# The low parts of the decay masks made by ScalarE, head by head, in place of one GpSimd operation over all heads

### What is the reference?

```python
x = x + mamba2(layernorm(layernorm(x)), ...)      # per head: h = h * exp(dt*A) + dt * x B^T ; y = C h
x = x + cross_attention(layernorm(x), ctx, ctx, adj, mask, ...)
x = x + feed_forward(layernorm(x), ...)

def step(h, inputs):
    dtk, xk, Bk, Ck = inputs
    decay = jnp.exp(dtk * A)
    h = h * decay[:, :, None, None] + dtk[:, :, None, None] * xk[..., None] * Bk[:, None, None, :]
    y = jnp.einsum('bhpn,bn->bhp', h, Ck)
    return (h, y)
```

### Which lines change?

For each chunk, GpSimd makes the high part alone. The low part is made by ScalarE in eight multiplies of the 128x128 triangle, one for each head, with a factor per partition. ScalarE gets a "dmask" stage in the two tables: in steady state 90 ticks (4.5 slots) ahead of the first exponential of that chunk's decays, in the first batch directly ahead of it. The seg matmuls of heads 0 to 3 wait for GpSimd's operation and for four of the multiplies, those of heads 4 to 7 for all eight. The diff, with the other lines of the tables left out:

```diff
@@ -107,24 +107,24 @@
-    ("dmask", 0): {"pool": -820}, ("seg", 0, 0): {"pe": -583, "act": -596}, ("seg", 1, 0): {"pe": -477, "act": -485},
+    ("dmask", 0): {"pool": -820, "act": -686}, ("seg", 0, 0): {"pe": -583, "act": -596}, ("seg", 1, 0): {"pe": -477, "act": -485},
-    ("dmask", 1): {"pool": -719}, ("seg", 0, 1): {"pe": -356, "act": -356}, ("seg", 1, 1): {"pe": -370, "act": -380},
+    ("dmask", 1): {"pool": -719, "act": -470}, ("seg", 0, 1): {"pe": -356, "act": -356}, ("seg", 1, 1): {"pe": -370, "act": -380},
-    ("dmask", 2): {"pool": -548}, ("seg", 0, 2): {"pe": -105, "act": -65}, ("seg", 1, 2): {"pe": -106, "act": -108},
+    ("dmask", 2): {"pool": -548, "act": -198}, ("seg", 0, 2): {"pe": -105, "act": -65}, ("seg", 1, 2): {"pe": -106, "act": -108},
...
@@ -155,26 +155,26 @@
...
-    ("op", 3): {"pe": 1522, "dve": 1550, "sp": 1570}, ("dmask", 0): {"pool": -1911}, ("seg", 0, 0): {"pe": -1893, "act": -1883},
+    ("op", 3): {"pe": 1522, "dve": 1550, "sp": 1570}, ("dmask", 0): {"pool": -1911, "act": -1884}, ("seg", 0, 0): {"pe": -1893, "act": -1883},
...
-    ("dmask", 2): {"pool": -330}, ("seg", 0, 2): {"pe": -475, "act": -746}, ("seg", 1, 2): {"pe": -472, "act": -733},
+    ("dmask", 2): {"pool": -330, "act": -747}, ("seg", 0, 2): {"pe": -475, "act": -746}, ("seg", 1, 2): {"pe": -472, "act": -733},
...
@@ -361,7 +361,7 @@
         PER = dict(
             pre_copied=CT,
             x_loaded=16, ctx_loaded=16, mask_loaded0=16, mask_loaded1=16, stats=C, mean_var=C, var_eps=2, rstd=1, normed=C, ln_x=C, residual=1,
-            conv_pool=0, tap_product=0, conv_dve=0, tanh=CT, silu=CT, z_tanh=C, dt_step=12, dt_exp=1, dt_series=2, dt_ready=4, gram_masked=C, decay_mask=2 * C, L=2 * C,
+            conv_pool=0, tap_product=0, conv_dve=0, tanh=CT, silu=CT, z_tanh=C, dt_step=12, dt_exp=1, dt_series=2, dt_ready=4, gram_masked=C, decay_mask=C, decay_mask_low=C * NH, L=2 * C,
             weights=C, x_dt=C, x_decayed=C - 1, x_D=C, y_inter=C - 1, y_gated=C, sumsq=C, meansq=C, gate_rstd=C, state_decayed=C - 2,
             stats2=C, mean_var2=C, var_eps2=C, rstd2=C, query_normed=C, x1_bias=C, k_high=2, k_low=2, q_biased=C, q_high=C, q_low=C,
             v_half=2, mask_bias=C, score_bias=16, k_out=16 * 4, q_out=16 * 4 * C,
@@ -645,8 +645,9 @@
                     if k == "seg":
 
                         c = stg[2]
-                        pe.wait_ge(sems["decay_mask"], at("decay_mask", b, 2 * (c + 1)))
                         j = stg[1]
+                        pe.wait_ge(sems["decay_mask"], at("decay_mask", b, c + 1))
+                        pe.wait_ge(sems["decay_mask_low"], at("decay_mask_low", b, NH * c + NH // 2 * (j + 1)))
                         pe.wait_ge(read(("seg", j, c), b), free_at(("seg", j, c), b))
                         for hl in range(2):
                             ins = mm(bank(("seg", j, c), b)[:, :], stril[:, :], dmask[:, hl, 4 * j:4 * j + 4, :].rearrange("p h i -> p (h i)"), hl == 0, hl == 1)
@@ -914,6 +915,15 @@
                         ct = stg[1]
                         act.wait_ge(full(("k", ct), b), full_at(("k", ct), b))
                         act.activation(kf[:, ct, :], bank(("k", ct), b)[:, :], ACT.Identity, bias=bk[:, ct:ct + 1]).then_inc(read(("k", ct), b), 1)
+                    if k == "dmask":
+                        c = stg[1]
+                        if b == 0 and c == 0:
+                            act.wait_ge(consts, total(consts))
+                        act.wait_ge(sems["dt_ready"], at("dt_ready", b, 4))
+                        last = latest([("seg", j, c - 1 if c else C - 1) for j in range(2)], b if c else b - 1)
+                        act.wait_ge(full(last, b if c else b - 1), full_at(last, b if c else b - 1))
+                        for h in range(NH):
+                            act.mul(dmask[:, 1, h, :], triu[:, :], dA2[:, 1, c, h:h + 1].bitcast(F32)).then_inc(sems["decay_mask_low"], 1)
                     if k == "seg":
                         c = stg[2]
 
@@ -1215,6 +1225,7 @@
                         dve.wait_ge(sems["dt_series"], at("dt_series", b, 2))
                         dve.wait_ge(sems["x_dt"], at("x_dt", b, 0))
                         dve.wait_ge(sems["decay_mask"], at("decay_mask", b, 0))
+                        dve.wait_ge(sems["decay_mask_low"], at("decay_mask_low", b, 0))
                         dve.wait_ge(full(("cum",), b - 1), full_at(("cum",), b - 1))
                         dve.scalar_tensor_tensor(dt[:, :, :], acc, 2.0, dts[:, 3, :, :], ALU.mult, ALU.add).then_inc(sems["dt_ready"], 1)
                         dve.wait_ge(sems["dt_ready"], at("dt_ready", b, 1))
@@ -1511,9 +1522,8 @@
 
                         last = latest([("seg", j, c - 1 if c else C - 1) for j in range(2)], b if c else b - 1)
                         pool.wait_ge(full(last, b if c else b - 1), full_at(last, b if c else b - 1))
-                        for hl in range(2):
-                            pool.tensor_tensor(dmask[:, hl, :, :], triu[:, :].rearrange("p (o i) -> p o i", o=1).broadcast_to([P, NH, P]),
-                                               dA2[:, hl, c, :].bitcast(F32).rearrange("p (h o) -> p h o", o=1).broadcast_to([P, NH, P]), ALU.mult).then_inc(sems["decay_mask"], 1)
+                        pool.tensor_tensor(dmask[:, 0, :, :], triu[:, :].rearrange("p (o i) -> p o i", o=1).broadcast_to([P, NH, P]),
+                                           dA2[:, 0, c, :].bitcast(F32).rearrange("p (h o) -> p h o", o=1).broadcast_to([P, NH, P]), ALU.mult).then_inc(sems["decay_mask"], 1)
                     if k == "gx":
                         c = stg[1]
                         pool.wait_ge(read(("xt", c), b), read_at(("xt", c), b))
```

More of the change, by code:

```diff
@@ L126 @@
     ("x1", 2): {"pe": 215, "dve": 230, "pool": 361}, ("xq", 2): {"dve": 352, "pool": 932}, ("q1", 2): {"pe": 363, "act": 348},
-    ("q2", 2): {"pe": 427, "act": 437}, ("qsplit", 2): {"dve": 481, "sp": 389}, ("qin", 2): {"sp": 482}, ("dmask", 3): {"pool": -259},
+    ("q2", 2): {"pe": 427, "act": 437}, ("qsplit", 2): {"dve": 481, "sp": 389}, ("qin", 2): {"sp": 482}, ("dmask", 3): {"pool": -259, "act": -10},
     ("seg", 0, 3): {"pe": 118, "act": 80}, ("seg", 1, 3): {"pe": 253, "act": 250}, ("gx", 3): {"pe": 161, "act": 151, "dve": 177, "pool": 375},
@@ L163 @@
     ("x1", 0): {"pe": -633, "dve": -505, "pool": -520}, ("xq", 0): {"dve": -318, "pool": -72}, ("q1", 0): {"pe": -467, "act": -700},
-    ("q2", 0): {"pe": -438, "act": -678}, ("qsplit", 0): {"dve": -239, "sp": -760}, ("qin", 0): {"sp": -661}, ("dmask", 1): {"pool": -1243},
+    ("q2", 0): {"pe": -438, "act": -678}, ("qsplit", 0): {"dve": -239, "sp": -760}, ("qin", 0): {"sp": -661}, ("dmask", 1): {"pool": -1243, "act": -1023},
     ("seg", 0, 1): {"pe": -783, "act": -1006}, ("seg", 1, 1): {"pe": -784, "act": -1022},
@@ L176 @@
     ("q1", 2): {"pe": 170, "act": 142}, ("q2", 2): {"pe": 244, "act": 252}, ("qsplit", 2): {"dve": 285, "sp": 601}, ("qin", 2): {"sp": 636},
-    ("dmask", 3): {"pool": -196}, ("seg", 0, 3): {"pe": -250, "act": -298}, ("seg", 1, 3): {"pe": -138, "act": -249},
+    ("dmask", 3): {"pool": -196, "act": -299}, ("seg", 0, 3): {"pe": -250, "act": -298}, ("seg", 1, 3): {"pe": -138, "act": -249},
     ("gx", 3): {"pe": -343, "act": -538, "dve": -161, "pool": -194}, ("z", 3): {"pe": -87, "act": -240, "dve": -42}, ("w", 3): {"dve": -95},
```

### What does the profiler show before the change?

The page is one execution under the profiler, slowest core; times in us unless marked ns, Lnnn a source line. Parts: engine busy times, 40 slices in busy tenths (PEclk is TensorE's granted clock), DMA queues, the critical chain, the costliest instruction groups (busy, mean ns, idle before and its releaser), DMA issues.

```text
span 1217.8 us, 30182 instructions
## 1 busy us (share of the span) xinstructions
PE 1136.8 (93%) x10448; PEld 847.4 (70%) x10448; DVE 994.8 (82%) x2518; ACT 804.2 (66%) x1500; POOL 605.8 (50%) x531
## 2 busy tenths in 40 slices
PE   7788999999999999999999999999999999987797
PEld 5556677777777677777687777767777777766554
DVE  5857788788879888888889887988879887877786
ACT  2224786678766777778677876777567776677632
POOL 4643367326734475436642673446541673330376
PEclk9899999999999999999999999999999999999999
DMA  7122305510353014500531034301541023252003
GB/s 233 45 43 79 71 1 136 134 37 27 95 113 99 27 54 97 152 6 27 139 108 60 27 84 117 106 23 33 119 121 46 27 79 84 75 160 101 24 24 140
DMA packets 101813, 96.55 MB, mean 79 GB/s; under 512 B 17341, under 2 KB 76992, under 8 KB 100896
## 3 DMA queue, kind: packets, MB, share of 16 engines
q1 hardware_dynamic: 92912, 76.42, 21.7%
q0 software_dynamic: 6528, 17.57, 6.4%
q10 hardware_dynamic: 2224, 0.62, 0.2%
HBM read 71.49 MB, written 27.26 MB: 81 GB/s over the span
## 4 chain that ended last, share of the span: by engine, by line
PE 65%; DVE 16%; issue 9%; ACT 4%; DMA 2%; POOL 1%; SPq 1%; DVEq 0%; POOLq 0%; ACTq 0%
PE pm L563 29%; PE pt L768 12%; PE ps L563 8%; PE po L787 8%; DVE T L1427 3%; PE ps L819 2%; ACT PT L985 1%; DVE PT L1433 1%; PE pt L563 1%; DVE zt L1389 1%; PE po L794 1%; DVE xc L1412 1%; DVE ti L1368 1%; DMA q_st<-q_d 1%; DVE L L1265 1%
## 5 line engine op out<-in xcount | busy, mean ns | idle before, releaser
L1023 ACT ACTIVATE T<-T,nmx 128x512 f32<-128x512 f32 x512 | 365.2, 723 | 108.9 <-DVE nmx L1427 105.5
L1427 DVE CUSTOM_DVE_ANT_0 T<-ps,am 128x512 f32<-128x512 f32 x512 | 349.0, 686 | 96.9 <-PE ps L563 94.0
L768 PE MATMUL pt<-ident,T 128*128 128x128 f32 x2048 | 309.5, 274 | 15.4 <-ACT PT L985 14.2
L768 PEld LDWEIGHTS pt<-ident,T 128*128 128x128 f32 x2048 | 246.7, 141 | 94.6 <-issue 38.2
L563 PE MATMUL ps<-k_st,q_st 128*128 128x512 f32 x512 | 259.0, 506 | 2.2 <-DMA q_st<-q_d 1.7
L985 ACT COPY PT<-pt 128x512 f32<-128x512 f32 x352 | 202.3, 575 | 3.8 <-PE pt L768 3.7
L1515 POOL TENSOR_TENSOR dmask<-triu,dA 128x1024 fp32r<-128x1024 f32 x64 | 131.9, 2129 | 47.4 <-DVE dA L1225 47.4
L787 PE MATMUL po<-PT,va 128*17 128x128 f32 x4096 | 137.0, 274 | 9.7 <-issue 5.0
L787 PEld LDWEIGHTS po<-PT,va 128*17 128x17 f32 x4096 | 102.4, 97 | 33.2 <-issue 32.0
L1490 POOL TENSOR_TENSOR xc<-xc,ygT 128x512 f32<-128x512 f32 x90 | 119.4, 1326 | 7.5
L563 PEld LDWEIGHTS ps<-k_st,q_st 128*128 128x128 f32 x512 | 96.8, 189 | 31.5 <-issue 26.8
(11 more groups left out here) (232 smaller groups left out, 2009.0 us busy)
## 6 DMA issues: line engine op xcount, KB each, us to landing
k_st<-k_d SPq DMA_DIRECT2D x256, 64.0 KB, 2.2
q_st<-q_d SPq DMA_DIRECT2D x256, 64.0 KB, 2.4
am<-in_mask SPq DMA_DIRECT2D x8, 1024.0 KB, 5.4
k_d<-kp SPq DMA_DIRECT2D x32, 256.0 KB, 2.6
am<-in_adj POOLq DMA_DIRECT2D x8, 1024.0 KB, 9.4
q_d<-qp SPq DMA_DIRECT2D x128, 64.0 KB, 1.6
xio<-in_x SPq DMA_DIRECT2D x8, 512.0 KB, 4.1
xio<-in_ctxT SPq DMA_DIRECT2D x8, 512.0 KB, 4.7
```

What stands on the lines that cost most here:

```text
L768: ins = pe.transpose(pt[u % 2][:, kt * P:(kt + 1) * P], T[:, u % RING, kt * P:(kt + 1) * P], ident[:, :])
L1023: act.activation(T[:, u % RING, :], T[:, u % RING, :], ACT.Exp, bias=nmx[:, u % RING:u % RING + 1], scale=-1.0).then_inc(sems["probs"], 1)
L1427: dve.tensor_tensor_reduce(T[:, u % RING, :], ps[(a * UNITS + u) % S_BANKS][:, :], ams[a % 2][:, qt, :], -1.0, 3e38, ALU.add, ALU.min, nmx ...
```

### How long did it take before?

| | |
|---|---|
| time, median of 3 runs | 1223.69 us (1221.44 to 1224.51) |
| the profiled execution, its own time | 1219.6 us |
| its span | 1217.8 us |
| TensorE busy (matmul) | 1136.8 us, 93% |
| VectorE busy | 994.8 us, 82% |
| ScalarE busy | 804.2 us, 66% |
| GpSimd busy | 605.8 us, 50% |
| mean granted TensorE clock | 0.991 |
| the chain that ended last, by engine | TensorE 65%, VectorE 16%, issue 9%, ScalarE 4%, GpSimd 1% |

### What happened to the run time?

The kernel now needs 2.9% more time.

The changed kernel takes 1259.52 us (median; 1255.76 to 1261.0) against 1224.1 us for the kernel before: a ratio of 1.029, 95% interval 1.027 to 1.030, or 35 us more. The prediction had 1231 us with a range up to 1245 us: the kernel became slower, as forecast, but by 35 us and not by 7.

A forecast was written before the change was run, and what follows sets the result against it. TensorE was taken to set the pace, busy 146.46 of 150 us. The sum was 1223.7 + 7 (28 bursts) + 3 (first batch) - 3 (GpSimd's relief) = 1231 us, with a range of 1219 to 1245 us.

The forecast's parts named there:

- A burst costs 2.1 to 3.0 us of ScalarE, all of them 68 to 97 us: On ScalarE: from rows of 267 and 378 ns, eight multiplies take 2.1 to 3.0 us, all 32 bursts 68 to 97 us.
- 28 bursts cost TensorE 0.2 to 0.3 us each, 6 to 8 us in all: Bursts stand ahead of ScalarE's exponentials and evacuations; TensorE loses 0.2 to 0.3 us to each of 28, 6 to 8 us.
- the mean still fits: In a 150 us stretch, four bursts lift ScalarE from 109 to about 118 to 121 us, which still fits.
- One or two bursts of the first batch in series with TensorE, 2 to 4 us: First batch, TensorE chain-bound: multiplies just ahead of waiting decay matmuls may put one or two bursts in series, 2 to 4 us.
- GpSimd's shorter masks and less interference with VectorE give back 2 to 4 us: GpSimd's shorter masks and less interference with VectorE give back 2 to 4 us, entered as 3 us off the time.
- almost none of GpSimd's 68 us is on the path: GpSimd loses 32 mask products, 68 us; it is half idle, so almost none of that is on the path setting the end.

### Why the prediction of a slightly slower kernel was right in direction and far off in size

**The main cause.** ScalarE's bursts of eight multiplies, 2.44 us each, stand at places where ScalarE has no idle time to take them, and what they hold up is what TensorE, the engine that sets the pace, needs next. Of the 35 us, 23 come with 14 bursts: those of chunks 0 and 3 in batches 1 to 7. With the first batch's bursts moved and those 14 given back to GpSimd the kernel took 1223.6 us against 1246.7 with them on ScalarE; giving back the other 14 instead, those of chunks 1 and 2, left 1245.0. (Some 4 of the 23 us are a dip of the clock in one batch, told under what stays open.) The other 13 us come from three bursts of the first batch in series with TensorE, and from the clock that TensorE lost behind the waits: with these bursts moved into ScalarE's idle stretches, and nothing else, the kernel took 1246.7 us in place of 1259.5. The two differences are legs of one way, from 1259.5 over 1246.7 to 1223.6 us, and so add up by themselves; what they show is that nothing is left against the kernel before, with 18 of the 32 bursts still on ScalarE.

**A burst costs 2.1 to 3.0 us of ScalarE, all of them 68 to 97 us: right.** A burst takes 2.44 us and the multiplies are 78.2 us of busy time at 393 ns each. The Trainium skill (ScalarE: Activation LUTs, "What ACT_TABLE_LOAD costs") gives 186 ns + 0.833 ns per column, 93 ns more for an operand per partition, and an overlap of 93 ns between neighbours; for 128 columns that is an estimate of 386 ns, and eight in a row at 293 ns. This trace agrees: median 392 ns, and 2.44 us for eight.

**28 bursts cost TensorE 0.2 to 0.3 us each, 6 to 8 us in all: the step that failed most.** The later batches lost 23 to 25 us: in most of them 1.4 us at chunk 0's burst, 1.3 at chunk 1's (regained further on), nothing at chunk 2's and 0.7 to 1.8 at chunk 3's. The forecast took ScalarE's load over 150 us (109 of 150 us, then 118 to 121) and said that the mean still fits. It does, and it is not what counts. TensorE and ScalarE follow fixed sequences, and TensorE is busy 146 of 150 us: what it loses there is caught up only where it waits for something else. What counts is the idle time of ScalarE between the burst and the next thing TensorE takes from it. In ScalarE's timeline of the kernel before, at the place of chunk 0's burst (561.7 us; an idle stretch stands in brackets):

```profile
560.06 0.72 ACT L1023 ACTIVATE T<-T,nmx 128x512 f32<-128x512 f32 x1
560.69 0.57 ACT L985 COPY PT<-pt 128x512 f32<-128x512 f32 x1
561.16 0.63 ACT L979 ACTIVATE tsz<-xc 128x512 f32<-128x512 f32 x1
561.69 0.71 ACT L1023 ACTIVATE T<-T,nmx 128x512 f32<-128x512 f32 x1
562.78 0.72 ACT L1023 ACTIVATE T<-T,nmx 128x512 f32<-128x512 f32 x1 [0.38 <-DVE nmx L1427]
563.41 0.57 ACT L985 COPY PT<-pt 128x512 f32<-128x512 f32 x1
563.87 0.23 ACT L908 ACTIVATE ecum<-pm 128x64 f32<-128x64 f32 x1
563.99 0.63 ACT L979 ACTIVATE tsz<-xc 128x512 f32<-128x512 f32 x1
```

0.38 us of idle time in the lines shown, and 0.99 us in all up to 571 us. After the change, at the same work:

```profile
585.75 0.63 ACT L989 ACTIVATE tsz<-xc 128x512 f32<-128x512 f32 x1
586.28 2.44 ACT L926 ACTIVATE dmask<-triu,dA 128x128 fp32r<-128x128 f32 x8
588.62 1.32 ACT L1033 ACTIVATE T<-T,nmx 128x512 f32<-128x512 f32 x2
589.85 0.57 ACT L995 COPY PT<-pt 128x512 f32<-128x512 f32 x1
```

The exponential behind the burst starts when it ends, at 588.62, and the evacuation behind that one ends at 590.4. TensorE still has other matmuls to do at that moment, but a few units on it stands idle for an evacuation and for another copy of ScalarE's, where it waited for neither before:

```profile
592.28 0.63 PE L769 MATMUL pt<-ident,T 128*128 128x128 f32 x4 [0.61 <-ACT PT L995]
594.16 1.13 PE L563 MATMUL pm<-xqT,wq 128*128 128x128 f32 x8 [0.57 <-ACT OnT L984]
```

At chunk 2's burst ScalarE has time. Before, and after:

```profile
610.05 0.58 ACT L985 COPY PT<-pt 128x512 f32<-128x512 f32 x1
611.89 0.37 ACT L962 ACTIVATE qf<-pm,bq 128x128 f32<-128x128 f32 x1 [1.26 <-PE pm L563]
```

```profile
635.90 0.58 ACT L995 COPY PT<-pt 128x512 f32<-128x512 f32 x1
636.37 2.46 ACT L926 ACTIVATE dmask<-triu,dA 128x128 fp32r<-128x128 f32 x8
638.72 0.36 ACT L972 ACTIVATE qf<-pm,bq 128x128 f32<-128x128 f32 x1
```

Before the change it idles 1.26 us right there and 1.31 us again 3 us later; the burst takes these up, and TensorE's delay does not grow. At chunk 1's burst ScalarE has more idle time, but too late:

```profile
606.83 2.44 ACT L926 ACTIVATE dmask<-triu,dA 128x128 fp32r<-128x128 f32 x8
609.17 0.71 ACT L1033 ACTIVATE T<-T,nmx 128x512 f32<-128x512 f32 x1
609.78 0.56 ACT L995 COPY PT<-pt 128x512 f32<-128x512 f32 x1
610.25 0.58 ACT L944 COPY x<-pm 128x512 f32<-128x512 f32 x1
612.96 0.60 ACT L904 ACTIVATE zt<-pm 128x512 f32<-128x512 f32 x1 [2.14 <-PE pm L563]
```

```profile
610.97 1.95 PE L563 MATMUL pm<-proj,xnT 128*128 128x512 f32 x4 [1.07 <-ACT x L944]
```

The gap of 2.14 us comes only behind the copy of x, for which TensorE has by then waited 1.07 us, where it waited for nothing before. That this burst costs nothing in the end is GpSimd's doing, below. Cutting all the later bursts into pairs over four slots saved only 5.7 us: it spared TensorE the wait at chunk 1's place and part of that at chunk 3's, but not the 1.4 us at chunk 0's, and spread chunk 2's multiplies beyond the idle time there, which then cost 1.6 us.

**One or two bursts of the first batch in series with TensorE, 2 to 4 us: the second step that failed.** It was 12.8 us. Three bursts are in series, not one or two. TensorE after the change:

```profile
65.88 0.66 PE L664 MATMUL pm<-ident,xc 128*128 128x128 f32 x4 [0.50 <-DVE ti L1297]
69.75 1.57 PE L563 MATMUL pm<-dmask,stril 128*128 128x512 f32 x4 [3.22 <-ACT dmask L926]
```

Before, the same decay matmuls started at 66.73 us. ScalarE got to the multiplies for chunk 1 only after the copy of xt, which itself waits for TensorE; it had idled 8.4 us ahead of that copy, with the multiplies' inputs ready. The three waits are 3.2, 2.1 and 2.7 us. And the forecast had no term for the clock. Up to the first exponential TensorE was busy 63.1 us for matmuls that took 54.7 before, with the granted clock at 0.66 of full speed from 80 to 90 us and at 0.54 from 90 to 100 us; the clock has two levels, 1.2 and 2.4 GHz, and the mean lies between them. With those waits filled by needless products, TensorE's own work took 56.1 us and the kernel 1251.4 us, 8.1 less, though the bursts were still in series. In the traces 4.3 us of the gain were there at the first exponential and 1.3 more in the first batch; 3.8 came far behind the fill, in the batch told under what stays open, and can't be put down to it. The 56.1 us are not those of a lucky execution: with the bursts moved and no fill, four traces have 55.0 to 58.3 us there, and the two traces with the bursts in series and no fill have 63.1 and 63.2. The Trainium skill (TensorE: Matmul & The Clock Gate, "What's actually happening") says that the clock is gated down by default and that activity releases it; the runs with a fill agree, as the mean granted clock up to the first exponential rose from 0.78 to 0.87 and 0.88. The waits and the slower work (8.0 + 8.4 us) are slightly more than the 14.8 us of late start; TensorE's other idle time in that stretch was 1.6 us shorter.

**GpSimd's shorter masks and less interference with VectorE give back 2 to 4 us: right in kind, too small, and spent elsewhere.** In each of batches 1 to 7 TensorE had stood 0.91 us for a product of VectorE's, yg, that took 2.6 us beside a GpSimd addition. With one mask product less on GpSimd it took at most 1.04 us, and TensorE no longer waited. Before, and after:

```profile
594.22 0.63 PE L691 MATMUL pm<-ident,yg 128*128 128x128 f32 x4 [0.91 <-DVE yg L1305]
```

```profile
620.32 0.60 PE L692 MATMUL pm<-ident,yg 128*128 128x128 f32 x4
```

TensorE's delay, which chunk 1's burst had just raised by 1.3 us, falls by 1.4 us here, 1.07 of them at these transposes: some 10 us in seven batches given back, and some 9 lost just ahead of it. With the low parts of chunks 1 and 2 made by GpSimd again, and those of chunks 0 and 3 by ScalarE, the product took 2.6 us again, TensorE waited 0.9 us for it again, and neither the loss nor the gain occurred. Net, nothing clear is left: with the low parts of chunks 0 and 3 alone back on GpSimd (from batch 1 on) the kernel took 1223.6 us against 1224.4, a ratio of 0.999 with an interval from 0.998 to 1.000. The forecast said that almost none of GpSimd's 68 us is on the path, since it is half idle; one wait of TensorE's behind VectorE did hang on them.

**What stays open.** Between batches 5 and 6 the changed kernel loses 7.1 us where the other batches lose 2 to 4. Some 4 us of this are the clock: over the last 14 units of that batch TensorE is busy 36.1 us at a mean granted clock of 0.82, and in the kernel with the fill in the first batch, whose bursts stand at the same places there, 31.7 us for the same matmuls at 0.95, with a loss of 3.3 us. So the bursts alone do not set off the dip. It is there with chunks 1 and 2 on GpSimd, and not with chunks 0 and 3 there, where the batch loses 1.4 us; what sets it off is not shown. Bursts for chunks 0 and 3 put at other places of ScalarE's sequence were not tried, nor chunk 1's low part on ScalarE without the wait for the copy of x, which would show what GpSimd's relief is worth alone.

### What carries over to other kernels?

Before work moves onto an engine of a kernel in fixed slots, look up that engine's idle time in the timeline just behind each place where the work will stand, as far as the next result that the pacing engine takes from it; a mean load says nothing about it, and idle time behind that result comes too late. Here bursts of equal size cost TensorE about 1.4 us at three places and nothing at the fourth. Look as well for the waits of the pacing engine that the relieved engine was behind, here through the slower work of a third engine: they can pay for one of the bursts and hide its price in the total. In a stretch where TensorE waits on a chain, price each new wait with the slower clock that may follow it (here 8.0 us of waits came with 8.4 us of slower work), and put work whose inputs are ready ahead of an engine's next wait, not behind it.

### What did the runs show of the hardware?

VectorE's slow cases came from GpSimd, and not only from the masks. Its product yg (two inputs in SBUF, 128x512) takes 0.69 us as a rule, and in the kernel before 2.6 us once in each of batches 1 to 7, just while GpSimd adds two SBUF tiles of 128x1024 (VectorE's line, then GpSimd's):

```profile
591.45 2.62 DVE L1305 TENSOR_TENSOR yg<-ti,tsz 128x512 f32<-128x512 f32 x1
```

```profile
591.12 2.41 POOL L1501 TENSOR_TENSOR xnr<-xio,xnr 128x1024 f32<-128x1024 f32 x1
```

With one mask product less ahead of it, GpSimd's addition starts 1.9 us ahead of the product and no longer 0.3 us:

```profile
618.86 1.03 DVE L1316 TENSOR_TENSOR yg<-ti,tsz 128x512 f32<-128x512 f32 x1
```

```profile
616.94 2.41 POOL L1512 TENSOR_TENSOR xnr<-xio,xnr 128x1024 f32<-128x1024 f32 x1
```

In both cases the product ends 0.54 us after the addition has ended. Its mean over the kernel falls from 1137 to 751 ns, 12 us in all. The Trainium skill (GPSIMD Engine Reference, "Key points") says that GpSimd shares its SBUF interfaces with VectorE and contends with VectorE's instructions that have two SBUF inputs; the rows agree. TensorE regained 1.07 us of this in each of batches 1 to 7, and had lost 1.3 us to chunk 1's burst just ahead of it.
